# A DLRM tower on one core: ten small tables looked up in pairs by one-hot products, sixteen gathered

### What does this kernel compute?

```python
e = jnp.stack([tbl_0[ids[:, 0]], tbl_1[ids[:, 1]], ..., tbl_25[ids[:, 25]]], axis=1)
combined = jnp.concatenate([dense[:, None, :], e], axis=1)             # 512 x 27 x 128
interactions = jnp.einsum('bfd,bgd->bfg', combined, combined)          # 27 x 27 per sample
z = jnp.concatenate([dense, interactions[:, iu, ju]], axis=1)          # pairs f < g: 351
h = jnp.concatenate([z, dense], axis=1)                                # 607
h = jnp.maximum(h @ W_top1 + b_top1, 0.0)                              # 512
h = jnp.maximum(h @ W_top2 + b_top2, 0.0)                              # 256
y = h @ W_top3                                                         # 512 x 1
```

### Which lines change?

Ten tables are looked up, in five pairs: eight of 1000 rows, two of 1250. The ids arrive once as 10 x 512 and are spread over the partitions by a product with a selector; a one-hot instruction is 125 x 1024, for both tables of a pair, in three buffers in place of eight. The first pair's tables arrive in halves. A pair takes 4 products for each of its 8 or 10 row blocks. Lookups are stored densely in `featL`, and VectorE copies them into the feature tile, which has two buffers in place of four. Sixteen tables are gathered (64 indirect DMAs). No gathered group is turned before the last pair. Gram products are issued in halves, with layers of earlier tiles and transposes between them. The last layer's product has the samples in partitions.

```diff
-    RAW, OH = 3, 8
-    WARM = 14
+    OH = 3
+    ROWS = 2
+    WARM, WARM_ON = 4, 6
+    ACT_AT = [6] + [3] * (NP - 1)
...
-        featT = sb("featT", [P, TILES, NQ, NS, SLOT])
-        xT = sb("xT", [P, TILES, P])
+        featT = sb("featT", [P, 2, NQ, NS, SLOT])
+        featL = sb("featL", [P, TILES, NJ, P])
+        small_ids_sb = sb("small_ids_sb", [NL, B], I32)
+        ids_all = sb("ids_all", [P, 2, 2, B])
+        onehot = sb("onehot", [P, OH, 2, B], F32R)
...
 @block.scalar
-                for g in range(NG):
-                    if turn(0, g) > NL:
-                        features(0, g)
+            def spread_ids(p):
+                act.wait_ge(ids_spread, p + 1)
+                if p >= 2:
+                    act.wait_ge(onehot_used, onehots_before(p - 1))
+                nc.scalar.copy(ids_all[0:KR, p % 2, :, :], mlp_ps[0:KR, :, :]).then_inc(ids_ready, 1)
+            def store_lookups(p):
+                act.wait_ge(onehot_used, onehots_before(p + 1))
+                for m in range(2):
+                    nc.scalar.copy(featL[:, :, 1 + 2 * p + m, :],
+                                   gram_ps[:, p % 2, m, :].rearrange("d (t p) -> d t p", t=TILES)).then_inc(lookup_stored, 1)
...
 @block.vector
+            def onehots(p, k):
+                n = onehots_before(p) + k
+                if n >= OH:
+                    dve.wait_ge(onehot_used, n - OH + 1)
+                nc.vector.tensor_scalar(onehot[0:KR, n % OH, :, :], ids_all[0:KR, p % 2, :, :],
+                                        row_no[0:KR, kinds.index(LK[p]), k:k + 1], None,
+                                        ALU.is_equal).then_inc(onehot_made, 1)
+            def join(t, fs, tables_stored):
+                ...
+                nc.vector.tensor_copy(dst, featL[:, t, fs, :].rearrange("d f (s q) -> d f s q", s=NS)).then_inc(joined, 1)
...
 @block.tensor
+            def spread(p):
+                ...
+                for m in range(2):
+                    one_table = select[:, 2 * p + m:2 * p + m + 1]
+                    every_row = bass.AP(one_table.tensor, one_table.offset, [list(one_table.ap[0]), [0, KR]])
+                    last = nc.tensor.matmul(mlp_ps[0:KR, m, :], every_row, small_ids_r[:, :], start=True, stop=True)
+                last.then_inc(ids_spread, 1)
...
-            for i in range(NL):
-                lookup(i)
-                ...
-                if i > 0:
-                    turn_features((i - 1) // NG, (i - 1) % NG)
+            for p in range(NP):
+                if p >= 2:
+                    pe.wait_ge(lookup_stored, 2 * (p - 1))
+                chunks = list(range(LK[p] - 1))
+                chunks.insert(ACT_AT[p], LK[p] - 1)
+                for i, k in enumerate(chunks):
+                    if i == 1 and p + 1 < NP:
+                        spread(p + 1)
+                    ...
+                    if p == NP - 1 and i % 2 == 0 and i // 2 < NG:
+                        ...
+                        turn_features(0, i // 2)
+                    lookups(p, k, first=(i == 0), stop=(i == LK[p] - 1))
+            turn_features(1, 0)
+            turn_features(1, 1)
+            ...
+            gram(0, (0, 1))
+            turn_features(1, 2)
+            turn_features(1, 3)
+            layer1_start(0)
+            gram(0, (2, 3))
+            gram(1, (0, 1))
+            turn_pairs(0)
+            layer1(0)
+            gram(1, (2, 3))
+            turn_features(2, 0)
+            layer2(0)
+            ...
+            gram(3, (2, 3))
+            layer2(2)
+            layer3(2)
...
 def kernel(**inputs):
-    SMALL = 8
+    SMALL = (8, 2)
```

More of the change, by code:

```diff
@@ L42, in bass_dlrm_tower, with onehots_before, parts_through @@
     KR = 125
-    LK = [tbl.shape[0] // KR for tbl in small_tables]
+    LK = [small_tables[2 * p].shape[0] // KR for p in range(NP)]
     LKMAX = max(LK)
-    RAW, OH = 3, 8
-    WARM = 14
[L47 to L52, removed]
+    kinds = sorted(set(LK))
+    OH = 3
+    ROWS = 2
+    WARM, WARM_ON = 4, 6
+    NJ = 1 + NL
+    ACT_AT = [6] + [3] * (NP - 1)
+    assert all(small_tables[i].shape[0] == LK[i // 2] * KR for i in range(NL))
+    def onehots_before(p):
+        return sum(k - 1 for k in LK[:p])
+    def parts_through(p):
+        return 4 + 2 * p
     with ExitStack() as ctx:
@@ L100, in bass_dlrm_tower @@
+        table_in = [None, None] + [sem(f"table_in_{i}") for i in range(2, NL)]
         ident_zero, ident_ready, pad_zero = sem("ident_zero"), sem("ident_ready"), sem("pad_zero")
[L101 to L105, removed]
@@ L128, in pairs_block @@
                 return (mlp_ps[0:KP, 1, 0:P], gram_ps[0:KP, 1, 0, 0:P], gram_ps[0:KP, 1, 1, 0:P])[c]
-            return mlp_ps[0:KP, 1, c * P:(c + 1) * P]
-        def turn(t, g):
[L133 to L145, removed]
+            return gram_ps[0:KP, t % 2, 0, c * P:(c + 1) * P]
@@ L147, in bass_dlrm_tower, with h2_block, y_block, first_half @@
+        def h2_block(t, j):
+            if t == LAST:
+                return mlp_ps[:, j, 0:P]
+            return (gram_ps[:, t % 2, 0, 3 * P:4 * P], gram_ps[:, t % 2, 1, P:2 * P])[j]
+        def y_block(t):
+            return gram_ps[:, t % 2, 0, 0:1]
+        def turn(t, g):
+            return t * NG + g
         block = ctx.enter_context(nc.Block())
+        PARTS = (slice(0, KR // 16 * 16), slice(KR // 16 * 16, KR))
         @block.sync
         def _(sp):
[L151 to L158, removed]
+            def first_half(h, m):
+                k = LK[0] // 2
+                src = small_tables[m].rearrange("(p k) d -> p k d", p=KR)
+                for part in PARTS:
+                    sp.dma_start(table_sb[part, 0, m, h * k:(h + 1) * k, :],
+                                 src[part, h * k:(h + 1) * k, :]).then_inc(first_in[2 * h + m], 16)
+            def table(i):
+                p = i // 2
+                if p >= 2:
+                    sp.wait_ge(lo_ready, parts_through(p - 2))
@@ L166, in _ @@
-            small_table(1)
+            sp.dma_start(small_ids_sb[:, :], small_ids).then_inc(small_ids_in, 16)
+            for h in range(2):
+                for m in range(2):
+                    first_half(h, m)
+            table(2)
+            table(3)
             sp.dma_start(x_sb[:, :, :], dense.rearrange("(p t) d -> p t d", t=TILES)).then_inc(x_in, 16)
-            for i in range(2, NL):
-                small_table(i)
+            for i in range(4, NL):
+                table(i)
             sp.dma_start(par_sb[:, :], params).then_inc(par_in, 16)
@@ new lines, in last_onehot @@
+            def last_onehot(p):
+                k, kind = LK[p] - 1, kinds.index(LK[p])
+                act.wait_ge(ids_ready, p + 1)
+                if p >= 2:
+                    act.wait_ge(act_onehot_used, p - 1)
+                distance = onehot_act[0:KR, p % 2, :, :]
+                nc.scalar.activation(distance, ids_all[0:KR, p % 2, :, :], ACT.Abs,
+                                     bias=neg_row_no[0:KR, kind, k:k + 1]).then_inc(distance_made, 1)
+                act.wait_ge(distance_made, p + 1)
+                nc.scalar.activation(onehot_act[0:KR, p % 2, :, :], distance.bitcast(F32), ACT.Relu, scale=-1.0,
+                                     bias=one[0:KR, :]).then_inc(act_onehot_made, 1)
@@ L215, in hidden1 @@
-            def hidden1(t):
-                if t >= 2:
+                if t >= 2 and g == 0:
+                    act.wait_ge(gram_done, NCH * (t - 1))
+                dst = featT[:, t % 2, :, :, NJ + fs[0]:NJ + fs[-1] + 1].rearrange("d q s f -> d f s q")
+                src = tr_ps[:, n % 2, 0:len(fs), :].rearrange("d f (s q) -> d f s q", s=NS)
+                nc.scalar.copy(dst, src).then_inc(tr_stored, 1)
+            def hidden1(t, js):
+                if t >= 2 and js[0] == 0:
                     act.wait_ge(h2_done, J2 * (t - 1))
-                for j in range(J1):
-                    act.wait_ge(h1_done, t * J1 + j + 1)
+                for j in js:
+                    act.wait_ge(h1_done, t * J1 + (j + 1 if t == LAST else j // 2 * 2 + 2))
@@ L305, in _ @@
-            hidden1(LAST)
-            hidden2(LAST)
-            result(LAST)
+                nc.scalar.copy(y_sb[:, t:t + 1], y_block(t)).then_inc(y_ready, 1)
+            act.wait_ge(ids_spread, 1)
+            nc.scalar.copy(ids_all[0:KR, 0, 0, :], mlp_ps[0:KR, 0, :]).then_inc(ids_ready, 1)
+            for h in range(2):
+                for m in range(2):
+                    first_high(h, m)
+            act.wait_ge(ids_ready_dve, 1)
+            act.wait_ge(row_no_ready, 2)
+            act.wait_ge(one_ready, 1)
@@ new lines, in _ @@
+            last_onehot(0)
+            spread_ids(1)
+            for p in range(NP):
+                if p + 1 < NP:
+                    high_part(p + 1, 0)
+                    high_part(p + 1, 1)
+                    if p >= 1:
+                        spread_ids(p + 1)
+                    last_onehot(p + 1)
+                if p == 1:
```

(184 more changed lines are left out.)

311 lines of the change are left out of this document (95 added, 216 removed).

### What did one profiled run look like?

The page is one execution under the profiler, slowest core; times in us unless marked ns, Lnnn a source line. Parts: engine busy times, 40 slices in busy tenths (PEclk is TensorE's granted clock), DMA queues, the critical chain, the costliest instruction groups (busy, mean ns, idle before and its releaser), DMA issues.

```text
span 161.1 us, 3369 instructions
## 1 busy us (share of the span) xinstructions
PE 100.6 (62%) x1476; PEld 80.1 (50%) x1476; DVE 49.1 (30%) x101; ACT 57.0 (35%) x91; POOL 74.0 (46%) x79
## 2 busy tenths in 40 slices
PE   6689899797525342150023226637998869894994
PEld 6567688584321111030012116415988659694992
DVE  5559899938241211010000000006105202500700
ACT  3089999953260000002117000300046406930132
POOL 4777877777777777775074770770000000000000
PEclk9999999999975555555555555555589999999999
DMA  3999889999821211121011210110000000000000
GB/s 74 278 285 259 248 174 217 244 237 252 231 68 57 57 49 49 49 63 51 0 44 37 54 49 20 33 53 16 4 0 4 4 4 0 0 4 4 4 0 1
DMA packets 5554, 13.20 MB, mean 82 GB/s; under 512 B 1862, under 2 KB 1862, under 8 KB 5540
## 3 DMA queue, kind: packets, MB, share of 16 engines
q1 hardware_dynamic: 3236, 8.27, 20.4%
q0 software_dynamic: 2304, 4.72, 11.4%
HBM read 12.98 MB, written 0.00 MB: 81 GB/s over the span
## 4 chain that ended last, share of the span: by engine, by line
PE 33%; another core or an unknown queue 32%; POOL 11%; issue 9%; DMA 5%; DVE 4%; ACT 4%; ACTq 0%; DVEq 0%
POOL rows L196 11%; PE gram_ps L485 8%; PE mlp_ps L421 6%; PE mlp_ps L446 5%; PE gram_ps L402 4%; DMA rows<-in_tbl,ids_sb 4%; PE tr_ps L392 4%; PE mlp_ps L418 2%; ACT featT L206 2%; DVE onehot L356 2%; PE mlp_ps L414 1%; DMA ids_sb<-in_ids 1%; PE mlp_ps L471 1%; PE tr_ps L421 1%
## 5 line engine op out<-in xcount | busy, mean ns | idle before, releaser
L196 POOL DMA_INDIRECT rows<-in_tbl,ids_sb x72 | 73.2, 1017 | 33.6 <-issue 20.7
L485 PE MATMUL gram_ps<-onehot,table_hi 125*128 125x512 f32 x56 | 23.9, 445 | 15.6 <-issue 10.8
L402 PE MATMUL gram_ps<-featT 128*32 128x27 f32 x1024 | 18.4, 212 | 21.5 <-issue 20.7
L356 DVE TENSOR_SCALAR onehot<-small_ids_sb,row_no 125x512 fp32r<-125x512 int32 x56 | 23.8, 484 | 21.8 <-remote 11.1
L402 PEld LDWEIGHTS gram_ps<-featT 128*32 128x32 f32 x1024 | 14.5, 128 | 26.3 <-issue 24.9
L206 ACT COPY featT<-tr_ps 128x512 f32<-128x512 f32 (+1 forms) x20 | 18.6, 982 | 21.7 <-PE tr_ps L392 15.7
L315 DVE STREAM_TRANSPOSE gramT<-gram_ps 128x864 f32<-128x864 f32 x4 | 4.3, 1083 | 64.8 <-remote 40.7
L485 PE MATMUL gram_ps<-onehot,table_lo 125*128 125x512 f32 x56 | 22.6, 421 | 0.0
L485 PEld LDWEIGHTS gram_ps<-onehot,table_hi 125*128 125x128 f32 x56 | 11.2, 201 | 22.9 <-issue 15.3
L266 ACT COPY featT<-gram_ps 128x512 f32<-128x512 f32 x8 | 8.5, 1057 | 35.4 <-remote 30.7
L392 PE MATMUL tr_ps<-ident,rows 128*128 128x128 f32 x72 | 12.4, 304 | 12.4 <-ACT featT L206 11.2
(11 more groups left out here) (47 smaller groups left out, 74.0 us busy)
## 6 DMA issues: line engine op xcount, KB each, us to landing
table_sb<-in_tbl SPq DMA_DIRECT2D x8, 448.0 KB
small_ids_sb<-in_small_ids SPq DMA_DIRECT2D x8, 256.0 KB
rows<-in_tbl,ids_sb POOLq DMA_INDIRECT x72
w1p_sb<-in_w_pairs SPq DMA_DIRECT2D x1, 702.0 KB
w1d_sb<-in_w_dense SPq DMA_DIRECT2D x1, 512.0 KB
w_sb<-in_w SPq DMA_DIRECT2D x1, 512.0 KB
table_sb<-in_tbl SPq DMA_DIRECT2D x8, 52.0 KB
x_sb<-in_dense SPq DMA_DIRECT2D x1, 256.0 KB
```

Of the source, the lines that this page charges most:

```text
L196: pool.indirect_dma_start(out=rows[:, t % 2, f, :], out_offset=None, in_=tables[f][:, :], in_offset=bass.IndirectOffsetOnAxis(ap=ids_sb[:, ...
L356: nc.vector.tensor_scalar(onehot[0:KR, n % OH, :], small_ids_sb[0:KR, i % RAW, :], row_no[0:KR, kind, k:k + 1], None, ALU.is_equal).then_i ...
L402: last = nc.tensor.matmul(gram_ps[SLOT * s:SLOT * (s + 1), t % 2, q // QB, (q % QB) * F:(q % QB + 1) * F], own, own[:, 0:F], start=True, s ...
L485: return nc.tensor.matmul(bank, part[0:KR, i % 2, k, :], rows_of_k[0:KR], start=start, stop=stop)
```

### What were the times without the change?

| | before |
|---|---|
| median of 3 runs | 162.9 us (162.82 to 165.71) |
| profiled execution, its own time | 162.9 us |
| its span in the trace | 161.1 us |
| TensorE busy | 100.6 us (62%) |
| VectorE, ScalarE, GpSimd busy | 49.1, 57.0, 74.0 us |
| granted TensorE clock, mean | 0.778 |

### What was expected?

GpSimd's gathers were taken to bound the kernel: 64 end at 90.3 us, near 97 with some 6 us of waits; a 47 us tail makes a 144 us span, 145 us with 1.8 us beside it, between 132 and 158.

### Did it help?

Run time went down by 7.3%.

| | before | changed |
|---|---|---|
| median of 12 runs | 163.6 us (162.3 to 167.4) | 161.0 us (150.0 to 177.9) |
| ratio of the shorter executions | 1 | 0.927 (95% interval 0.922 to 0.933) |
| profiled execution, its own time | 162.9 us | 161.7 us |
| its span in the trace | 161.1 us | 159.9 us |
| last gather issued (end, in the trace) | 108.4 us | 108.2 us |

The changed kernel is 7% faster by the ratio, and its median is 1.6% lower. Of 12 executions of it five took 150.0 to 152.1 us and seven 160.3 to 177.9, those of the kernel before 162.3 to 167.4: the ratio compares the shorter ones of either kernel, and so do the times of the experiments where nothing else is said.

What follows compares the result with a forecast made beforehand.

Steps and rivals of the forecast that it cites:

- The main cause, eight gathers fewer: On GpSimd: 64 gathers in place of 72, 32 at 1.49 us and 32 at 1.24, ending at 90.3 us if none waits.
- GpSimd's gathers bound the kernel: In the kernel before, GpSimd's gathers set the time up to 108.4 us, the last of 72, with 52.7 us of tail following.
- The tail: Behind the last gather to the span's end: 47 us, 6 less than before, with more of tiles 0 and 1 done.
- The waits of GpSimd: Gathers waiting as the last lookup pair runs partly in the slow stage: some 6 us, so gathers end near 97 us.
- The end of the lookups: VectorE sets the pace, 35 us of one-hots and 12 of low parts: lookups begun near 9 us end near 57.
- The rival forecast: Slow stage catches some 15 wide one-hots, lookups end at about 105 us, time about 170 us; chance of slower 0.08.

### Why the forecast of 145 us missed the shorter executions by 6 and the others by more

The forecast was 145 us (its sum gives 145.8), between 132 and 158. The five shorter of 12 executions took 150.0 to 152.1 us, the seven others 160.3 to 177.9, above that range; the kernel before took 162.3 to 167.4.

**The main cause, eight gathers fewer, was right.** The kernel gathers 64 table tiles in place of 72. With eight gathers put back, into a buffer that nothing reads, the changed kernel took 162.1 and 163.4 us, as long as the kernel before (161.4 to 162.9 beside it). In these shorter executions all else in the change together moved the time by less than 2 us. The forecast priced a gather at 1.24 us, 10 us for eight; measured were 12, or 1.5 each.

**"GpSimd's gathers bound the kernel" was right in effect, but not as a chain of gathers with a tail.** If it were, then sparing GpSimd its waits would shorten the kernel. Row buffers for three tiles, and transposes of tile 1 moved ahead of tile 0's products, each left it at 149 to 150.5 us. What counts is that the other engines crawl, that is do next to nothing, while gathers follow one another without a gap behind the lookups: without the gathers of tiles 2 and 3 the kernel took 112.2 us, and with plain loads of the same size in their place 110.1, and in the traces of both the first half of tile 0's Gram products, which needs no row of those tiles, took 1.3 us; with all gathers and eight more it took 35.5. The 32 gathers take 40 us to issue and cost 38.

**The tail was the step that failed.** The time from the last gather to the end of the span was taken as 47 us, 6 less than before, "as more of tiles 0 and 1 is done by then and stores and halves fill gaps". Four traces of the changed kernel had 50.4 to 51.7 us, the one with eight more gathers 52.2, where the kernel before had 52.7. Little more of the tiles is done by then, because work that is free to run beside gathers hardly runs. With eight more gathers the first Gram product came at 60.4 us, 26 us earlier than in the kernel before (86.2), and the kernel ended at the same time. Halves and a new order fill gaps of an engine that lacks data, not those of one that crawls. Nor was the tail of the kernel before all at full clock, as the forecast read it: the granted clock was 0.51 from 108.4 to 118 us. With a tail of 51 to 52 us the forecast's own sum, with 97 us to the end of the gathers and 1.8 us beside the span, gives the 150 us that were measured; but no trace is of an execution near 150 us, so the 97 us themselves are not shown.

**The waits of GpSimd came out in size by luck.** About 6 us were forecast in place of 11.6, for tile 0's transposes in the last pair of lookups. With eight more gathers, in an execution whose lookups didn't crawl, there was no wait there. There was one of 6.8 us at the 57th of the 64 gathers, for transposes of tile 1 that stand on TensorE behind tile 0's crawling products, which the forecast didn't name.

**The end of the lookups came out right for another reason, and the danger in them was seen too small.** VectorE was to set their pace, 35 us for the one-hots. One took 0.753 us, not 0.96, so they were 28 us. In the kernel with eight more gathers the lookups were done at 58 us (57 forecast), but TensorE set their pace: it was busy without a gap from 20 to 50 us, and the one-hots waited 8.1 us for its products. The rival forecast had the crawl catching the wide one-hots, for 170 us. All four traces of the changed kernel, of executions of 160.4 to 167.3 us, show such an early crawl: from about 18 us to where GpSimd stops near 47 us, most one-hots come 1.4 to 3.3 us apart, some up to 8.5, and GpSimd waits 14 to 22 us at its 33rd gather for tile 0's transposes, which the change had moved into the last pair. The forecast let the crawl begin near 45 us in all executions. That the seven executions of 160 to 178 us all have the early crawl and the five of 150 to 152 don't is inferred: one of the seven is traced, and none of the five.

**Left open:** what in a gather holds up the other engines, and why the early crawl comes in some executions only. Gathers without a gap are not enough for a crawl: with eight more gathers and no early crawl, TensorE did its lookup products back to back from 30 to 50 us, while VectorE worked and gathers took 1.26 us and 0.3 between them; the crawl came from 61 us on, as VectorE's work ended and gathers took 0.95 and 0.3. Whether VectorE's work, the slower gathers or the longer products keep it off was not tried. Spacing the gathers of tiles 2 and 3 by 0.5 us with a fill on GpSimd brought the 64 products down from 35.5 to 4.2 us; yet the kernel took 147.8 to 153.7 us, since the last gather came at 129 us and tile 3's work had to wait for it. A spacing that is shorter, or that ends once TensorE has caught up, was not tried.

### What carries over to other kernels?

Where a trace shows engines that get on in single instructions, with half a microsecond or more on "issue" or "remote" between them, while GpSimd gathers without a gap, count that stretch as nearly lost: here every gather taken away gave back 1.2 to 1.5 us, about its 1.25 us of issue, and rearranging the work beside the gathers gave nothing. Before taking a tail from one stage of a profile and making it shorter, ask what the work that is to be done earlier would run beside. And the end of the gathers alone doesn't tell the time: with spaced gathers the last one ended at 128.9 us in place of 108.2, and that execution was 8 us shorter (153.7 against 161.7). Leave the gathers out once, and put plain loads in their place once, to learn what they cost. Last, look at every execution and not only at the shortest: this change gains 7% in five of 12 and hardly anything, or less than nothing, in the others.

### What did the runs show of the hardware?

- Beside gathers 1.25 us apart TensorE issued 128 records of independent Gram products in 35.5 us; beside gathers 1.76 us apart in 4.2 us; beside plain loads at 91 GB/s in 1.3 us. Such a stretch outlasts the gathers: the rate came back 3.5 to 4.6 us after GpSimd's last one.
- The Trainium skill, page "SBUF — State Buffer", section "Who interferes with whom", states that only the port pair shared by VectorE and GpSimd causes contention, as an exclusive lock. The trace of before fits one side of that: a gather took 1.19 us while VectorE was busy, with table loads under way too, and 0.94 us when it was idle. But TensorE, which by that section shares no port, crawled beside gathers, with VectorE idle; there the measurement decides. What holds TensorE up, a port or something else, no run here shows.
- The granted TensorE clock fell to 0.50 (1.2 GHz) within the crawl, where TensorE was nearly idle (busy 3.8 of 25 us, with eight gathers more), and was 0.96 from 120 us to the end of that trace, once it was busy. The crawl is not the clock: at a granted clock of 0.50 the changed kernel's TensorE did 60 Gram records in 1.06 us once the crawl was over, and ScalarE and VectorE stood still in it too.
